# A gated cross-attention and local-attention block: the opening stage rewritten, and the token shift moved in the transfer queue

### What does this kernel compute?

```python
x = x + tanh(g_xattn) * xattn(ctx, layernorm(x), mask, b)     # the opening
h = layernorm(x)                                              # the opening
for i in range(6):
    h = attn_layer(shift_tokens(h), Wqkv[i], q_scale[i], k_scale[i], Wo[i]) + h
    h = ffn_layer(shift_tokens(h), ln_g[i], ln_b[i], W1[i], b1[i], W2[i], b2[i]) + h
x = x + tanh(g_ffn) * h

def xattn(memory, query, seq_mask, b):       # 8 heads of depth 16, 32 keys
    logits = (Q * depth ** -0.5) @ K.T + b + -1e30 * (1 - seq_mask)
    return softmax(logits) @ V

def shift_tokens(t):                         # second half of the channels, one token later
    a, s = split(t, 2, -1)
    return concatenate([a, pad(s, one token ahead)[:, :-1]], -1)
```

### Which lines change?

Opening: the 16 blocks' mean and variance come from `bn_stats` and `bn_aggr` in place of sums, centring, squares and sums; the inverse root from Ln and Exp on ScalarE and one Newton step. The mask is added on TensorE by a matmul with the identity; the sums of the exponents over each head are a second small matmul beside the weighted values, and the division comes last, on the weighted values. The value blocks are made on GpSimd. `x` is loaded batch by batch from ScalarE's queue, and the small loads are put in another order. Each engine's program goes through the batches skewed. The shift of batch 0 waits for batch 0 alone. Body: in slot (2, 2) the token shift is issued ahead of the value copies. The rest of the diff regroups the body's slots into named functions, with the instructions of each engine in the same order.

```diff
         def _(sp):
-            sp.dma_start(const[:, :], consts[:, 0:C_BODY]).then_inc(const_in, 16)
-            sp.dma_start(start_const, consts[:, C_BODY:C_END]).then_inc(start_const_in, 16)
-            sp.dma_start(x_tok[:, :, :], x.rearrange("b (t p) c -> p (b t) c", p=P)).then_inc(x_in, 16)
+            for n, src in enumerate((g_xattn, g_ffn)):
+                sp.dma_start(gates[:, n:n + 1], src.rearrange("(o n) -> o n", o=1).to_broadcast([P, 1])).then_inc(gates_in, 16)
+            sp.dma_start(ident, consts[:, C_IDENT:C_COS_Q]).then_inc(ident_in, 16)
             sp.dma_start(ctx_k[:, :, :], ctx_mem[:, :, 0:DIM].rearrange("b k c -> k b c")).then_inc(ctx_in, 16)
...
+                        if (u, s) == (2, 2) and nominal + 1 < TURNS:
+                            sp.wait_ge(shifted_ready, BLOCKS * (it + 1))
+                            shift_tokens((i + 1) % BATCHES)
                         ago, half = v_chunk(nominal, u, s)
                         if half is not None:
                             spread_values(BLOCKS * it + u - ago, half, (u - ago) % 2, nominal == 0 and u == ago)
-                        if (u, s) == (2, 2) and nominal + 1 < TURNS:
-                            sp.wait_ge(shifted_ready, BLOCKS * (it + 1))
-                            shift_tokens((i + 1) % BATCHES)
...
+            load_pieces(0, 0, 0)
             load_wo(0)
             load_ff(0)
-            for first in range(0, PIECES, 2):
+            for first in range(2, PIECES, 2):
                 load_pieces(0, first, first)
-            sp.wait_ge(stream_ready, BATCHES)
+            sp.wait_ge(stream_ready, 1)
             shift_tokens(0)
...
         def _(act):
-            act.wait_ge(small_in, 16 * 4)
+            for b in range(BATCHES):
+                act.dma_start(x_tok[:, b * BLOCKS:(b + 1) * BLOCKS, :], x[b].rearrange("(t p) c -> p t c", p=P)
+                              ).then_inc(x_in[b], 16)
...
+            def std_seed_x(n, b):
+                act.wait_ge(moments_ready, BATCHES * n + b + 1)
+                act.activation(h_seed[:, b, :], h_moments[:, b, :, 1], ACT.Ln, bias=ln_eps[:, :]).then_inc(log_var_x_ready, 1)
+                act.wait_ge(log_var_x_ready, BATCHES * n + b + 1)
+                act.activation(h_seed[:, b, :], h_seed[:, b, :], ACT.Exp, scale=-0.5).then_inc(std_seed_x_ready, 1)
...
         def _(dve):
...
+            def moments(n, b):
+                if n == 0:
+                    dve.wait_ge(x_in[b], 16)
+                else:
+                    dve.wait_ge(residual_ready, b + 1)
+                for i in range(BLOCKS):
+                    last = dve.bn_stats(h_stats[:, b, i, :], tiles[b][:, i, :])
+                last.then_inc(stats_ready, 1)
+                dve.wait_ge(stats_ready, BATCHES * n + b + 1)
+                for i in range(BLOCKS):
+                    last = dve.bn_aggr(h_moments[:, b, i, :], h_stats[:, b, i, :])
+                last.then_inc(moments_ready, 1)
+            def normed_x(n, b):
...
+                for i in range(BLOCKS):
+                    last = dve.tensor_scalar(h_x[b][:, i, :], tiles[b][:, i, :], h_moments[:, b, i, 0:1],
+                                             h_inv_std[:, b, i:i + 1], ALU.subtract, ALU.mult)
+                last.then_inc(x_normed, 1)
+            def logits_maximum(b):
+                dve.wait_ge(logits_ready, b + 1)
+                logits = ps[:, 2 * b:2 * b + 2, :].rearrange("p a n -> p (a n)").rearrange("p (m k) -> p m k", k=XKEYS)
+                dve.tensor_reduce(h_red[:, b, :], logits, AX, ALU.max).then_inc(logits_max_ready, 1)
+                dve.wait_ge(logits_max_ready, b + 1)
+                dve.tensor_scalar(h_red[:, b, :], h_red[:, b, :], xbias4[:, 0:1], None, ALU.add
+                                  ).then_inc(logits_max_biased, 1)
+                dve.wait_ge(logits_max_biased, b + 1)
+                dve.scalar_tensor_tensor(h_logit[b].rearrange("p (m k) -> p m k", k=XKEYS), logits, xbias4[:, 0:1],
+                                         wide(h_red[:, b, :], rows32), ALU.add, ALU.subtract
+                                         ).then_inc(logits_less_max, 1)
+            def attended_scale(b):
+                dve.wait_ge(attended_ready, b + 1)
+                dve.reciprocal(h_inv[:, b, :], ps[:, 2 * b + 1, 0:BLOCKS * XHEADS]).then_inc(inv_sums_ready, 1)
+                dve.wait_ge(inv_sums_ready, b + 1)
+                dve.scalar_tensor_tensor(h_T[b].rearrange("p a (h d) -> p (a h) d", d=XDEPTH),
+                                         ps[:, 2 * b, :].rearrange("p (m d) -> p m d", d=XDEPTH), tanh_gates[:, 0:1],
+                                         wide(h_inv[:, b, :], [P, BLOCKS * XHEADS, XDEPTH]), ALU.mult, ALU.mult
+                                         ).then_inc(attended_scaled, 1)
+            def residual_x(b):
+                dve.wait_ge(attended_scaled, b + 1)
+                dve.tensor_tensor(tiles[b], tiles[b], h_T[b], ALU.add).then_inc(residual_ready, 1)
...
+            normed_x(0, 3)
+            logits_maximum(0)
+            logits_maximum(1)
+            attended_scale(0)
+            residual_x(0)
+            logits_maximum(2)
+            moments(1, 0)
+            normed_x(1, 0)
+            attended_scale(1)
+            residual_x(1)
+            logits_maximum(3)
+            moments(1, 1)
+            normed_x(1, 1)
+            attended_scale(2)
+            residual_x(2)
+            moments(1, 2)
+            normed_x(1, 2)
+            attended_scale(3)
+            residual_x(3)
+            moments(1, 3)
+            normed_x(1, 3)
...
         def _(pe):
...
+            def logits_x(b):
                 pe.wait_ge(xT_kept, b + 1)
+                hidden_keys = mask_bf[:, b:b + 1, :].to_broadcast([P, XHEADS, XKEYS])
                 for i in range(BLOCKS):
+                    place = ps[:, 2 * b + i // 2, 256 * (i % 2):256 * (i % 2) + 256]
+                    nc.tensor.matmul(place.rearrange("p (h k) -> p h k", h=XHEADS), ident_bf[:, :], hidden_keys,
+                                     start=True, stop=False)
+                    last = nc.tensor.matmul(place, h_T[b][:, i, :], key_diag[:, b, :], start=False, stop=True)
                 last.then_inc(logits_ready, 1)
...
+            def attended(b):
...
+                        exp_part = h_expT[b][:, P * (2 * i + j):P * (2 * i + j + 1)]
+                        nc.tensor.matmul(ps[:, 2 * b, P * i:P * (i + 1)], exp_part, value_diag[:, 2 * b + j, :],
+                                         start=(j == 0), stop=(j == 1))
+                        last = nc.tensor.matmul(ps[:, 2 * b + 1, XHEADS * i:XHEADS * (i + 1)], exp_part, heads[:, j, :],
+                                                start=(j == 0), stop=(j == 1))
                 last.then_inc(attended_ready, 1)
```

More of the change, by code:

```diff
@@ L485, in _, with split_low, value_blocks, first_low @@
             pool.memset(ff_in[:, 0:1], 0.0).then_inc(setup_pool, 1)
+            def split_low(piece, n, count):
+                pool.wait_ge(wqkv_high_ready, count + 1)
+                pool.tensor_tensor(wqkv_low[:, piece], wqkv_raw[:, n, :], wqkv_high[:, piece].bitcast(F32),
+                                   ALU.subtract).then_inc(wqkv_low_ready, 1)
+            def value_blocks(b):
+                pool.tensor_tensor(value_diag[:, 2 * b:2 * b + 2, :],
+                                   ctx_v[:, b:b + 1, :].to_broadcast([P, 2, DIM]),
+                                   head_of_key.rearrange("p (a c) -> p a c", a=2), ALU.mult).then_inc(value_diag_ready, 1)
+            def first_low(i):
+                split_low(slice(i * PIECE, (i + 1) * PIECE), i % 2, i)
+            pool.wait_ge(ctx_in, 16 * 5)
+            pool.wait_ge(start_const_in, 16)
+            for b in range(BATCHES):
+                value_blocks(b)
+            for i in range(2):
+                first_low(i)
             pool.wait_ge(scales_in, 16 * 2)
@@ L510, in _ @@
             tables(0)
[L512 to L519, removed]
+            for i in range(2, PIECES):
+                first_low(i)
             def shift_low(u, count):
@@ L550, in refine, with normed_probs @@
                                        ).then_inc(inv_norm_ready, 1)
[L552 to L557, removed]
+            def normed_probs(it, nominal, u, s, K):
                 if in_body(nominal, u, s, WEIGH):
@@ L565, in slot, with inverse_norms, normed_chunk @@
                                        .to_broadcast([P, 4, KT]), ALU.mult).then_inc(probs_ready, 1)
[L566 to L581, removed]
+            def inverse_norms(it, nominal, u, s, step):
+                if in_body(nominal, u, s, SCALE):
+                    refine(step, 8 * it + 2 * u + (s - SCALE) // 2, (s - SCALE) // 2 % 2)
+            def normed_chunk(it, nominal, u, s, K):
                 if in_body(nominal, u, s, SCALE):
@@ L591, in slot, with next_tables, next_low, next_weights_low @@
```

(271 more changed lines are left out.)

295 lines of the change are left out of this document (118 added, 177 removed).

### What did one profiled run look like?

One profiled execution on the slowest core, in us unless ns is written; L12 is line 12 of the kernel. 1 busy time (PEld: TensorE's weight loads), 2 busy tenths in 40 slices (PEclk: granted clock), 3 DMA queues, 4 the chain that ended last, 5 costly groups with the idle time before them and its releaser, 6 DMA issues.

```text
span 1916.0 us, 79494 instructions
## 1 busy us (share of the span) xinstructions
PE 1645.8 (86%) x30084; PEld 1133.8 (59%) x30084; DVE 1508.1 (79%) x3369; ACT 1436.5 (75%) x5312; POOL 940.2 (49%) x1837
## 2 busy tenths in 40 slices
PE   2579899899898898898998898998889989889976
PEld 1456666666566566566666565665666666566653
DVE  6688887887778778778778687787788788788763
ACT  3378877878778778679778687787687787687771
POOL 1166555555355456455555464554554554445430
PEclk9689999999899999999999999999999999999997
DMA  3012222222222222222222222222222222212110
GB/s 102 22 47 65 56 58 53 54 69 55 55 52 58 58 60 60 62 50 59 57 50 67 60 55 51 52 58 68 59 57 58 49 50 60 59 47 50 49 44 23
DMA packets 203419, 106.27 MB, mean 55 GB/s; under 512 B 33830, under 2 KB 200100, under 8 KB 203044
## 3 DMA queue, kind: packets, MB, share of 16 engines
q1 hardware_dynamic: 203044, 101.19, 21.1%
HBM read 18.38 MB, written 1.05 MB: 10 GB/s over the span
## 4 chain that ended last, share of the span: by engine, by line
PE 38%; DVE 22%; ACT 20%; issue 12%; SPq 6%; DMA 1%; POOL 1%; ACTq 0%; DVEq 0%; POOLq 0%
ACT exps L698 9%; PE ps L1121 8%; PE ps L1136 7%; PE ps L1038 6%; DVE sin_part L860 3%; PE ps L1066 3%; ACT attn_T L722 3%; PE ps L1159 3%; DVE neg_max L848 3%; PE ps L1105 3%; DVE ps L881 3%; PE ps L1029 2%; SPq L411 2%; DVE norm L867 2%; PE ps L1182 2%
## 5 line engine op out<-in xcount | busy, mean ns | idle before, releaser
L698 ACT ACTIVATE exps<-ps,neg_max 128x64 f32<-128x64 f32 x1536 | 464.3, 323 | 159.5 <-DVE neg_max L848 156.3
L563 POOL TENSOR_TENSOR probs<-exps,inv_sum 128x256 f32<-128x256 f32 x384 | 236.1, 615 | 369.1 <-DVE inv_sum L927 360.5
L587 POOL TENSOR_TENSOR rotated<-rotated,twice_inv_norm 128x512 f32<-128x512 f32 x384 | 400.4, 1043 | 28.6 <-POOL twice_inv_norm L549 1.3
L698 ACT ACTIVATION_READ_ACCUMULATOR exps<-ps,neg_max 128x1 f32 x1536 | 328.5, 214 | 0.0
L860 DVE TENSOR_TENSOR sin_part<-ps,rot 128x256 f32<-128x256 f32 x768 | 286.6, 415 | 10.2 <-ACT squares L730 10.2
L1121 PE MATMUL ps<-wqkv_high,shifted_low 128*128 128x512 f32 x576 | 270.5, 470 | 13.9 <-DVE rotated L896 8.0
L896 DVE TENSOR_TENSOR rotated<-ps,sin_part 128x512 f32<-128x512 f32 x384 | 264.9, 690 | 15.3 <-PE ps L1105 4.9
L1105 PEld LDWEIGHTS ps<-const,rotated 128*128 128x128 f32 x1536 | 188.0, 143 | 134.8 <-issue 123.3
L881 DVE TENSOR_TENSOR ps<-ps,rot 128x512 f32<-128x512 f32 x384 | 264.8, 690 | 0.5 <-issue 0.5
L867 DVE TENSOR_REDUCE norm<-squares 128x8 f32<-128x512 f32 x384 | 259.6, 676 | 0.0
L537 POOL TENSOR_TENSOR correction<-seed 128x16 f32<-128x16 f32 x192 | 41.3, 215 | 437.7 <-ACT seed L734 437.7
(11 more groups left out here) (162 smaller groups left out, 3030.2 us busy)
## 6 DMA issues: line engine op xcount, KB each, us to landing
v_moved<-v_tokens SPq DMA_DIRECT2D x768, 64.0 KB, 2.1
v_moved<-v_tokens SPq DMA_DIRECT2D x764, 32.0 KB, 1.9
wqkv_raw<-in_L_ffn_Wqkv_dram SPq DMA_DIRECT2D x48, 192.0 KB, 3.0
wo_sb<-in_L_ffn_Wo_dram SPq DMA_DIRECT2D x6, 512.0 KB, 4.4
shifted<-stream SPq DMA_DIRECT2D x24, 128.0 KB, 2.4
shifted<-stream SPq DMA_DIRECT2D x24, 127.8 KB, 2.4
w_sb<-in_L_ffn_W_dram SPq DMA_DIRECT2D x6, 341.0 KB
out_dram<-x_tok SPq DMA_DIRECT2D x4, 256.0 KB, 2.5
```

The costliest lines, as they stand in the source:

```text
L587: pool.tensor_tensor(rotated[:, cs, :].rearrange("p (h d) -> p h d", h=8), rotated[:, cs, :].rearrange("p (h d) -> p h d", h=8), twice_inv ...
L698: last = act.activation(exps[:, s % 2, j, :], ps[:, scores_bank(s), j * KT:(j + 1) * KT], ACT.Exp, bias=neg_max[:, s % 2, j:j + 1], accum_ ...
```

### How fast was the old version?

| what | value |
|---|---|
| time, median of 3 runs | 1918.75 us (1914.7 to 1925.32) |
| profiled execution: its own time / its span | 1917.85 us / 1916.0 us |
| busy: PE, DVE, ACT, POOL | 86%, 79%, 75%, 49% |
| chain that ended last: PE, DVE, ACT, issue, SPq | 38%, 22%, 20%, 12%, 6% |
| mean granted clock of TensorE | 0.969 |

### What was predicted before the run?

The prediction saw the opening bound mostly by VectorE's chain and the body's long ScalarE waits by the transfer queue. 1918.75 - 28 (opening) - 20 (shift) gave about 1871 us, range 1850 to 1892.

### What happened to the run time?

The kernel now needs 2.5% less time.

The changed kernel takes 1874.19 us (1871.68 to 1877.5) against 1922.03 us for the kernel before in the same comparison: 47.8 us less, a ratio of 0.9751, 95% interval 0.9707 to 0.9796. Its profiled execution took 1871.68 us, with a span of 1869.9 us and a mean granted clock of 0.985.

A forecast was written before the change was run, and what follows sets the result against it.

The forecast's parts named there:

- its two parts: Opening: first projection near 58 us instead of 85.82, 28 us saved; body: token shift issued ahead of value copies, 20 us saved.
- The opening ends near 58 us: Opening: the first projection starts near 58 us instead of 85.82 us, 28 us saved.
- the sum of VectorE's work: Opening: 8 us per batch, so 32 us, plus 3 us for setup.
- The other terms: Opening: first batch starts at 5 us, 13 us of waits in skewed order, 5 us from last norm to projection.
- Work leaves VectorE: Opening: bias pass, exponent sums, probability scaling and one reduction of each norm leave VectorE.
- The five turns with weight loads give 4 us each: Body, turns loading feed-forward weights: the shift leaves 5.7 us earlier, 4 us of it counted in each, 20 us.
- The other 18 turns give little: Body: turns without weight loads gain little, since TensorE's output projection ends at the same moment.
- The strongest way to slower: Small dependent steps keep the opening at 85 us; value copies 1.2 us later in 24 turns delay TensorE: 1948 us; slower 0.02.

### Why the total was right and its parts were not

The main cause of the measured gain is the place of the token shift in the transfer queue. Moved alone in the kernel before, three lines, it took the time from 1923.03 to 1888.53 us, 34.5 us of the 47.8 us that the whole change gave. The rewritten opening gave the rest: 9.2 us with the shift left behind the copies (1913.75 us against 1922.93 us, by the interval 2 to 11 us), and about 14 us on top of the moved shift (1888.53 to 1874.19 us, from two comparisons). The forecast of 1871 us lay close to the 1874.19 us measured by luck, because its two parts missed in opposite directions: it had 28 us for the opening and 20 us for the shift.

- "The opening ends near 58 us": failed, it ended at 72.52 us. The step that failed is the sum of VectorE's work, put at 35 us (8 us per batch and 3 us of setup). The trace has 47.75 us. A norm takes 2.83 us of VectorE and not 2: 0.86 for the four `bn_stats`, 0.38 for the four `bn_aggr`, 3 x 0.16 for the Newton step and 1.11 for the scaling. Maximum and subtraction take 2.73 us (1.21 + 0.24 + 1.28) and not 2.4, scaling and residual 1.80 (0.36 + 0.75 + 0.69) and not 1.3: 10.2 us per batch, times four. Setup takes 4.4 us and not 3. The remaining 2.5 us come from passes drawn out while GpSimd worked (below). That this work counts in full was shown by doubling the statistics: 6.87 us more on VectorE made the first projection 6.03 us later. The other terms held in sum: 23 us were allowed for start, waits and end, and VectorE was idle for 24.75 us of the 72.5 us.
- "Work leaves VectorE": right in direction, but small. VectorE's busy time in the opening fell from 56.12 to 47.75 us only. The order did more: with the same instructions in lockstep (all four batches through one stage, then the next) the first projection came at 87.21 us, later than before the change (85.82 us), since VectorE then waited 24.8 us for the weighted values instead of 9.3 us. In lockstep these products ran at a granted clock of 0.50 throughout (27.4 us, against an estimated 14 us at full clock), so the order may have helped mostly by keeping the clock up for three of the four batches; this was not separated.
- A cost that the forecast did not count: the head sums on TensorE, that is the sums of the exponents over each head, made by a second small product beside the weighted values. The stage of weighted values for one batch takes 3.5 us at full clock (36.0 to 39.5 us) and 6.6 us at half clock (57.4 to 64.0 us), where four batches together took 7.32 us before. VectorE idles 6.86 and 2.39 us for it in the changed kernel. No run took the head sums back alone, so their share is read from the trace only.
- "The five turns with weight loads give 4 us each": the mechanism was right, the size was low. They gave 25.2 us, 5.0 us each. The forecast took the rest of the pipeline to make up for a part of the delay; in the trace the delay also brought TensorE's clock down. In the turn that lost most the engine idled 3.43 us, the granted clock fell to 0.50, and the same 1248 products took 71.07 us of busy time instead of 65.94 us. Over the five turns longer busy time is 12.5 us of the 25.2 us, and idle time the rest.
- "The other 18 turns give little": right, but for the first turn (next point). The others last 72 to 74 us in all kernels, with a wait of 3 to 4 us for the shift or with none. The reason given, that TensorE's output projection ends at the same moment, fits the one such turn looked at before the change: the wait ended at 558.53 us and the output projection at 558.67 us. Issuing the weight loads behind the shift instead, with the copies still ahead of it, took 1895.96 us and brought the five turns down just as well (72.8 to 74.1 us), so neither the copies alone nor a wait of this size is the cost, but the backlog of both.
- The first turn was counted among those that give little: wrong by 5.3 us. There the shift went out behind a run of 20 copies, where 12 are left ahead of it after the change, and ScalarE's wait of 4.99 us for it was on the path; with the shift moved alone, the stretch from first projection to first Gelu fell from 133.6 to 128.3 us.
- The strongest way to slower, copies pushed back by 1.2 us in each turn that hold up TensorE, did not occur: outside the five, a turn lasts 72.0 to 73.9 us after and 72.2 to 74.0 us before. The opening did not stay at 85 us either.

### What carries over to other kernels?

Where one queue issues transfers in order, ask of each transfer how soon its reader needs it: a small one with a near deadline behind loads and copies with a far one cost 34.5 us here, and moving either the small one or the loads cured the long turns. A wait in the trace is no loss by itself: the same wait cost nothing at 3 to 4 us and about 5 us of a turn where it reached 9 to 11 us, so compare the lengths of turns before pricing it. When operations are traded between engines, add up the new ones from the durations of like instructions, small dependent ones included, and look at the order as well: here the order of the batches, with what it did to TensorE's clock, was worth 14.7 us of the opening, and the work taken away was 8.4 us of VectorE's busy time.

### What did the runs show of the hardware?

TensorE's clock can stay at half level (1.2 of 2.4 GHz) through a stage in which the profile shows the engine always busy. With the opening in lockstep (all four batches through one stage, then the next) the weighted values ran for 27.4 us at a granted clock of 0.50, after gaps of 1.19 and 1.64 us before the stage. In the changed kernel the weighted values of two batches, with transpositions and the logits products of another batch between them, ran at 1.00 for 10 us. The last batch's ran at 0.50 there too, after gaps of 2.12 and 1.32 us. Which of these differences decides, the gaps or the mix of products, no run shows.

Some of VectorE's passes get longer while GpSimd works in SBUF. In the changed kernel four normalising passes (L922) took 2.97 us at 17.07 us instead of 1.11 us, while GpSimd ran a subtraction from 17.34 to 19.28 us, and the single ones reached 1078 ns instead of 340 ns:

```profile
L922 DVE TENSOR_SCALAR start_place<-x_tok,squares x8: 341/346/1078, 17.1 to 56.1; 128x128 f32<-128x128 f32 x8
```

The Trainium skill, "SBUF — State Buffer", section "Who interferes with whom", says that a VectorE instruction of this kind can enter a two-port mode that needs the port pair shared with GpSimd, and that whichever comes second is blocked for the whole instruction of the other. By that rule such a pass should be drawn out only when the two overlap, and the trace agrees: 340 ns alone, 1078 ns at the overlap. The residual sum at 48.86 us, which reads two tiles in SBUF, took 1358 ns instead of 692 ns beside a later such subtraction. GpSimd can be the one held up: where the next residual sum began at 57.54 us, a subtraction begun at 57.68 us took 1.45 us instead of 1.00 us, and the sum 728 ns. Not every pass is touched: four `bn_stats` at 19.96 us took their usual 0.86 us beside GpSimd's products. No run here separated the two engines, so the cause is read from the overlap.
